# First stage of an attention and feed-forward kernel: the first 512 tokens in halves, another order of loads, copies between statistics

### What does this kernel compute?

```python
xn = layernorm(x)                         # x: (4, 4096, 1024) float32, eps 1e-5
q, k, v = split(xn @ Wqkv.T + bqkv)       # 16 heads of 64
# attention over the 4 sequences at each position, softmax(scale * q k), mask on the first 32 columns
s = attention(q, k, v) @ Wproj.T + bproj
logits = xn @ sel_w.T + sel_b             # 8 logits for each of 1024 outputs
comp = xn @ comp_w.T + comp_b             # 8 components
f = comp taken at the argmax of the logits
out = x + s * silu(f)
```

### What does the change do?

The first token block is multiplied in two halves of 256 tokens for pieces 0 to 2 (three more units, so 99 instead of 96), then the rest of its pieces at 512 tokens. The transposes of tiles 4 to 7 stand after pieces 3, 4, 5 and 5. Loads of tiles 4 to 8 each wait for a weight piece (tile t for piece t-3), and the weight loads start after tile 1 instead of tile 2. TensorE runs 14 matmuls on a zeroed tile at the start, ScalarE takes a square root of a constant ahead of the first tile. VectorE's loop is split: the first half of a tile's statistics, the inverse root of the tile before, the copy of the tile two before, then the second half and the aggregate.

```diff
@@ -24,7 +24,9 @@
 NRING = 8
-NQKV = 96
+NTB = 2
+NP = 3 * NTB
+NQKV = 99
@@ -86,10 +88,26 @@
     return g // 16, g % 16
 
 
+def first_unit(piece, part):
+
+    return part * 3 + piece if piece < 3 else 3 + piece
+
+
 def qkv_unit(c, comp, tb):
-    if c < 2:
-        return tb * 6 + c * 3 + comp
-    return 24 + (c - 2) * 12 + comp * 4 + tb
+
+    piece = c * 3 + comp
+    if c >= NTB:
+        return NP * 4 + 3 + (piece - NP) * 4 + tb
+    return NP * tb + 3 + piece if tb else first_unit(piece, 1)
+
+
+def tiles_behind(tb, piece):
+
+    if tb == 0:
+        at = (3, 4, 5, 5) if NTB == 2 else (3, 4, 5, 6)
+    else:
+        at = (1, 2, 4, 5) if NTB == 2 else (1, 3, 5, 7)
+    return [4 * tb + 4 + i for i in range(4) if at[i] == piece] if tb < 3 else []
 
 
 def build_program():
...
@@ -208,6 +227,8 @@
             nn, rows = rows_of(t)
             if t >= NXT:
                 e.wait_ge(xn_ok, t - NXT + 1)
+            if 4 <= t < NP + 3:
+                e.wait_ge(w_in[t - 3], 16)
             e.dma_start(out=xt[:, t % NXT, :], in_=x_h[nn, rows, :]).then_inc(x_in[t % NXT], 16)
             if t == 3:
                 e.dma_start(out=bt[:], in_=bt_h).then_inc(bt_in, 16)
@@ -263,14 +284,16 @@
                 tr = e.transpose(bank[:, k * 128:(k + 1) * 128], xnb[:, t % 2, k * 128:(k + 1) * 128], ident[:])
             tr.then_inc(tr_pe, 1)
 
-        def qkv_matmuls(c, comp, tb):
-            u, i = qkv_unit(c, comp, tb), c * 3 + comp
+        def unit_matmuls(u, piece, tok, n):
             if u >= 6:
                 e.wait_ge(qkv_out, u - 5)
             for k in range(KC):
-                mm = e.matmul(qkv_bank(u), weight(i)[:, k, :], xnT[:, k, tb * 512:(tb + 1) * 512],
+                mm = e.matmul(qkv_bank(u)[:, 0:n], weight(piece)[:, k, :], xnT[:, k, tok:tok + n],
                               start=(k == 0), stop=(k == KC - 1))
             mm.then_inc(qkv_pe, 1)
+
+        def qkv_matmuls(c, comp, tb):
+            unit_matmuls(qkv_unit(c, comp, tb), c * 3 + comp, tb * 512, 512)
 
         def score_matmuls(j):
             c, n = j // 4, j % 4
@@ -315,23 +338,36 @@
             return mm
 
         e.wait_ge(const_ok, 6)
-        for t in range(4):
-            tile_transposes(t)
+        e.wait_ge(warm_ok, 1)
+        for i in range(14):
+            e.matmul(psum[2][:, 512:1024], ident[:], prod[:, 3, 0:512], start=True, stop=True)
+        tile_transposes(0)
+        tile_transposes(1)
+        e.wait_ge(tr_out, 2)
+        for piece in range(3):
+            weight_wait(piece)
+            unit_matmuls(first_unit(piece, 0), piece, 0, 256)
+        tile_transposes(2)
+        tile_transposes(3)
+        e.wait_ge(tr_out, 4)
+        for piece in range(3):
+            unit_matmuls(first_unit(piece, 1), piece, 256, 256)
         for tb in range(4):
-            e.wait_ge(tr_out, 4 * tb + 4)
-            for i in range(6):
+            if tb:
+                e.wait_ge(tr_out, 4 * tb + 4)
+            for piece in range(0 if tb else 3, NP):
                 if tb == 0:
-                    weight_wait(i)
-                qkv_matmuls(i // 3, i % 3, tb)
-                if tb < 3 and i in (1, 2, 4, 5):
-                    tile_transposes(4 * tb + 4 + (1, 2, 4, 5).index(i))
-        for c in range(2, NC):
+                    weight_wait(piece)
+                qkv_matmuls(piece // 3, piece % 3, tb)
+                for t in tiles_behind(tb, piece):
+                    tile_transposes(t)
+        for c in range(NTB, NC):
             for comp in range(3):
                 weight_wait(c * 3 + comp)
                 for tb in range(4):
                     qkv_matmuls(c, comp, tb)
-                    if (c, comp, tb) == (2, 0, 1):
-                        chunk_scores(0)
+                    if c == NTB and tb == 1 and comp < NTB - 1:
+                        chunk_scores(comp)
                     if (comp, tb) == (1, 2):
                         chunk_scores(c - 1)
         e.wait_ge(qkv_out, NQKV)
@@ -358,13 +394,16 @@
             e.activation(xnb[:, t % 2, :], xt[:, t % NXT, :], AF.Identity, scale=rstd[:, t:t + 1],
                          bias=nmr[:, t:t + 1]).then_inc(xn_ok, 1)
 
-        def qkv_evict(c, comp, tb):
-            u = qkv_unit(c, comp, tb)
+        def unit_evict(u, c, comp, tok, n):
             e.wait_ge(qkv_pe, u + 1)
             if comp < 2 and c >= 3:
                 e.wait_ge(prod_ok, (c - 2) * 4)
-            dst = vT[:, c, tb * 512:(tb + 1) * 512] if comp == 2 else qk[:, c % 3, comp, tb * 512:(tb + 1) * 512]
-            e.activation(dst, qkv_bank(u), AF.Identity, bias=bt[:, c * 3 + comp:c * 3 + comp + 1]).then_inc(qkv_out, 1)
+            dst = vT[:, c, tok:tok + n] if comp == 2 else qk[:, c % 3, comp, tok:tok + n]
+            e.activation(dst, qkv_bank(u)[:, 0:n], AF.Identity,
+                         bias=bt[:, c * 3 + comp:c * 3 + comp + 1]).then_inc(qkv_out, 1)
+
+        def qkv_evict(c, comp, tb):
+            unit_evict(qkv_unit(c, comp, tb), c, comp, tb * 512, 512)
 
         def ffn_evict(h):
             oc, w, half = half_of(h)
@@ -392,20 +431,27 @@
             e.activation(Fg[:, oc, half, :], Fg[:, oc, half, :], AF.Silu).then_inc(fg_ok, 1)
 
         e.wait_ge(const_ok, 6)
+        e.activation(std[:, NT:NT + 1], eps_t[:], AF.Sqrt)
         square_root(0)
         for t in range(4):
             square_root(t + 1)
             normalize(t)
         e.wait_ge(bt_in, 16)
+        for part in range(2):
+            for piece in range(3):
+                unit_evict(first_unit(piece, part), 0, piece, part * 256, 256)
+            if part == 0:
+                square_root(5)
+                normalize(4)
         for tb in range(4):
-            for i in range(6):
-                if tb < 3 and i in (0, 1, 3, 4):
-                    t = 4 * tb + 4 + (0, 1, 3, 4).index(i)
-                    if t + 1 < NT:
-                        square_root(t + 1)
-                    normalize(t)
-                qkv_evict(i // 3, i % 3, tb)
-        for c in range(2, NC):
+            for piece in range(0 if tb else 3, NP):
+                for t in tiles_behind(tb, piece):
+                    if t > 4:
+                        if t + 1 < NT:
+                            square_root(t + 1)
+                        normalize(t)
+                qkv_evict(piece // 3, piece % 3, tb)
+        for c in range(NTB, NC):
             for comp in range(3):
                 for tb in range(4):
                     qkv_evict(c, comp, tb)
@@ -417,15 +463,16 @@
         gate(7, 1)
 
     def vector_program(e):
-        def statistics(t):
+        def statistics(t, part):
             b = bn6[:, t % 2, :]
-            e.wait_ge(x_in[t % NXT], 16 * (t // NXT + 1))
-            if t >= 2:
-                e.wait_ge(var_ok, t - 1)
-            e.bn_stats(b[:, 0:6], xt[:, t % NXT, 0:512]).then_inc(stat_ok, 1)
-            e.bn_stats(b[:, 6:12], xt[:, t % NXT, 512:1024]).then_inc(stat_ok, 1)
-            e.wait_ge(stat_ok, 2 * t + 2)
-            e.bn_aggr(mv[:, t, :], b).then_inc(var_ok, 1)
+            if part == 0:
+                e.wait_ge(x_in[t % NXT], 16 * (t // NXT + 1))
+                if t >= 2:
+                    e.wait_ge(var_ok, t - 1)
+            e.bn_stats(b[:, part * 6:part * 6 + 6], xt[:, t % NXT, part * 512:part * 512 + 512]).then_inc(stat_ok, 1)
+            if part == 1:
+                e.wait_ge(stat_ok, 2 * t + 2)
+                e.bn_aggr(mv[:, t, :], b).then_inc(var_ok, 1)
 
         def inverse_root(t):
             e.wait_ge(std_ok, t + 1)
@@ -527,13 +574,15 @@
             e.tensor_tensor(out=outs[:, p % 2, :], in0=outs[:, p % 2, :], in1=xre[:, p % 8, :],
                             op=ALU.add).then_inc(out_ok, 1)
 
-        for step in range(NT + 3):
-            if step < NT:
-                statistics(step)
-            if 1 <= step <= NT:
-                inverse_root(step - 1)
-            if step >= 3:
-                tile_evict(step - 3)
+        for t in range(NT + 2):
+            if t < NT:
+                statistics(t, 0)
+            if 1 <= t <= NT:
+                inverse_root(t - 1)
+            if t >= 2:
+                tile_evict(t - 2)
+            if t < NT:
+                statistics(t, 1)
         e.wait_ge(bt_in, 16)
         for j in range(32):
             products(j)
@@ -554,6 +603,7 @@
     def gpsimd_program(e):
         e.memset(eps_t[:], 1e-5).then_inc(const_ok, 1)
         e.memset(ident[:], 0.0).then_inc(const_ok, 1)
+        e.memset(prod[:, 3, 0:512], 0.0).then_inc(warm_ok, 1)
         e.memset(Zr[:], 0.0).then_inc(const_ok, 1)
         e.wait_ge(const_ok, 3)
         e.affine_select(out=ident[:], in_=ident[:], compare_op=ALU.not_equal, fill=1.0, base=0,
@@ -562,7 +612,7 @@
         e.memset(Zr[0:64, 30:31], 1.0).then_inc(const_ok, 1)
         e.wait_ge(const_ok, 5)
         e.memset(Zr[64:128, 31:32], 1.0).then_inc(const_ok, 1)
-        e.wait_ge(x_in[2], 16)
+        e.wait_ge(x_in[1], 16)
         for i in range(NPIECE):
```

(3 more changed lines are left out.)

### What did one profiled run look like?

How to read it: one execution, slowest core, us unless ns; L and a number is a source line. 1 busy time by engine, 2 the same in 40 slices (tenths; PEclk the granted TensorE clock), 3 DMA queues, 4 the chain that set the end, 5 groups by cost and what they waited for, 6 DMA issues and landing times.

```text
span 1159.0 us, 14429 instructions; the slowest of 8 cores (1157.6 to 1159.0 us)
## 1 busy us (share of the span) xinstructions
PE 1126.4 (97%) x5376; PEld 511.8 (44%) x5376; DVE 640.0 (55%) x597; ACT 268.5 (23%) x292; POOL 86.0 (7%) x170
## 2 busy tenths in 40 slices
PE   3899999999999999999999999999999999999997
PEld 2444444444444444444444444444444444444443
DVE  5641311367646673766467557656673656355565
ACT  4543333311131113111211221122112211121111
POOL 1010000000000000000000000000000000000000
PEclk9999999999999999999999999999999999999999
DMA  9565222244333343343333334344332225554603
GB/s 238 128 138 100 38 37 37 37 82 74 55 69 59 56 81 56 55 82 60 68 55 63 65 55 80 57 73 64 55 73 37 37 37 118 90 105 76 103 38 109
DMA packets 36436, 85.17 MB, mean 73 GB/s; under 512 B 5520, under 2 KB 5648, under 8 KB 36368
## 3 DMA queue, kind: packets, MB, share of 16 engines
q0 software_dynamic: 23040, 41.95, 25.4%
q1 hardware_dynamic: 13328, 42.29, 13.7%
HBM read 117.52 MB, written 8.65 MB: 109 GB/s over the span
## 4 chain that ended last, share of the span: by engine, by line
PE 96%; DMA 3%; DVE 0%; issue 0%; POOL 0%; ACT 0%; SPq 0%; DVEq 0%; ACTq 0%; POOLq 0%
PE slot L313 81%; PE slot L271 14%; DMA ring<-w 2%; DMA xt<-x 1%; PE aux L281 1%; PE aux L263 0%; POOL ring L574 0%; DVE xnT L439 0%; DVE abuf L523 0%; DVE abuf L527 0%; SPq L211 0%; ACT vA L367 0%; ACT std L352 0%; DVE rstd L432 0%; DVE nmr L434 0%
## 5 line engine op out<-in xcount | busy, mean ns | idle before, releaser
L313 PE MATMUL slot<-xnT,ring 128*128 128x512 bf16 x4096 | 885.2, 379 | 1.0 <-ACT vA L367 1.0
L313 PEld LDWEIGHTS slot<-xnT,ring 128*128 128x128 bf16 x4096 | 400.6, 98 | 484.7 <-issue 1.9
L388 ACT ACTIVATE Cb<-slot,bt 128x1024 bf16<-128x1024 f32 x112 | 124.8, 1114 | 661.7 <-PE slot L313 661.7
L487 DVE SCALAR_TENSOR_TENSOR mask<-slot,bt,Mx 128x1024 uint16<-128x1024 f32 x112 | 143.7, 1283 | 165.7 <-PE slot L313 165.7
L500 DVE COPY_PREDICATED Fg<-mask,Cb 128x1024 bf16<-128x1024 uint16 x112 | 137.4, 1226 | 161.6 <-ACT Cb L388 161.6
L271 PE MATMUL slot<-xnT,ring 128*128 128x512 bf16 x768 | 171.4, 382 | 9.8 <-DVE xnT L439 8.1
L574 POOL DMA_DIRECT2D ring<-w x160 | 84.9, 532 | 1010.9 <-PE slot L313 813.0
L490 DVE SCALAR_TENSOR_TENSOR Mx<-slot,bt,Mx 128x1024 f32<-128x1024 f32 x112 | 143.8, 1284 | 12.8 <-DVE mask L487 1.4
L271 PEld LDWEIGHTS slot<-xnT,ring 128*128 128x128 bf16 x768 | 74.3, 98 | 101.4 <-issue 16.8
L448 DVE TENSOR_TENSOR prod<-qk 128x2048 bf16<-128x2048 bf16 x32 | 37.1, 1220 | 104.4 <-ACT qk L367 99.1
L367 ACT ACTIVATE qk<-slot,bt 128x512 bf16<-128x512 f32 x64 | 43.9, 687 | 75.1 <-PE slot L271 75.1
(11 more groups left out here) (31 smaller groups left out, 116.4 us busy)
## 6 DMA issues: line engine op xcount, KB each, us to landing
ring<-w POOLq DMA_DIRECT2D x160, 256.0 KB, 4.2
abuf<-awgt SPq DMA_DIRECT2D x64, 256.0 KB, 4.4
xt<-x SPq DMA_DIRECT2D x16, 512.0 KB, 9.9
xre<-xf SPq DMA_DIRECT2D x16, 512.0 KB, 10.3
out<-abuf SPq DMA_DIRECT2D x16, 512.0 KB, 3.7
awgt<-Aw SPq DMA_DIRECT2D x8, 32.0 KB, 1.9
bt<-btab SPq DMA_DIRECT2D x1, 80.0 KB, 9.2
```

Of the source, the lines that this page charges most:

```text
L313: mm = e.matmul(ps[:, q * 512:(q + 1) * 512], weight(i)[:, k, :], rows[:, k, tok:tok + 512], start=(k == 0), stop=(k == KC - 1))
L388: e.activation(dst, slot("c", h)[:], AF.Identity, bias=bt[:, col:col + 1]).then_inc(c_out, 1)
L487: e.scalar_tensor_tensor(out=mask[:, n % 2, :], in0=ps[:], scalar=bt[:, col:col + 1], in1=Mx[:, half, :], op0=ALU.add, op1=ALU.is_gt).then ...
```

### How long did it take before?

| | before |
|---|---|
| median of 3 runs (lowest to highest) | 1159.8 us (1159.48 to 1160.04) |
| the profiled execution, its time | 1160.54 us |
| its span, the slowest core (all cores) | 1159.0 us (1157.6 to 1159.0) |
| TensorE matmul busy | 1126.4 us, 97% of the span |
| VectorE / ScalarE / GpSimd busy | 640.0 / 268.5 / 86.0 us |
| chain that ended last | PE 96%, DMA 3% |
| projections of q, k, v (L271), 768 matmuls | 171.4 us busy, idle before them 9.8 us |
| transposes (L263), 128 matmuls | 11.4 us busy, idle before them 15.2 us |

### Did it help?

The edit cost 2.0% of the run time.

The changed kernel takes 1183.62 us (1183.03 to 1184.36) against 1160.04 us of the kernel before in the same series: ratio 1.0205, 95% interval 1.0194 to 1.0217, 23.6 us slower. The direction was forecast, the size was not: 1170.8 us was predicted, with 1177 as the upper end. In some executions the cores of one die run longer at a lower clock; the ratios, and the 1160.9 us of the kernel before that the experiments are measured against, are of the other executions.

A forecast was written before the change was run, and what follows sets the result against it. TensorE has hardly a gap from the projections' third chunk on, so the first stage's end decides, bound by a serial loop per tile. 1159.8 + 9 (second and third block) + 2 (second block's start) = 1170.8 us, range 1163.5 to 1177.

The forecast's parts named there:

- The loop: Per tile in the first stage: copy, second statistics, aggregate, normalization, transposes and hand-offs in series, 3.9 us against 3.45 before.
- The second and third block: From second to fourth block start: about 18.3 us a block, two 36.6, 9 us more than before.
- the start of the second block: End of the first block: second block starts at 42 to 46 us, 2 us later in the likeliest case.
- the late tiles 4 and 5: In the first block: with the loop and the two halves they eat the early start; no size of their own.
- The early start: First matmul: removed wait for tiles 2 and 3 and ScalarE's table load, worth some 5 us at that place.
- the early start would not reach the end: First stage: the gain at the first matmul does not reach the stage's end; the loop per tile eats it.
- The clock term: First units of TensorE: part of the 5.74 us two units take against 3.61 later is removed, some 2 us.
- extra 1.7 and 0.8 us for two tiles of a block: Two of four tiles per block: ScalarE first evicts a unit TensorE starts only after copy or transposes, 1.7 and 0.8 us more.
- The other side of the forecast: Loop stays hidden behind the matmuls, early start and warm clock remain, 5 + 2 us: about 1153 us; chance of faster 0.06.

### Why was the prediction right in direction and half the size?

The main cause of the measured outcome is a serial loop per tile, closed by VectorE's new order together with ScalarE's square root of the next tile ahead of each normalization. It makes about half of the 23.6 us. With the copies between the statistics as the only change to the kernel before, it took 1175.96 us against 1160.9 us, 15 us more, and 11 to 13 us more on the six cores that kept the full clock. In the changed kernel, with the square root moved behind the normalization alone, the time was 1171.79 us instead of 1183.62. The rest, some 11 us, comes from the order of the first token block and of the normalizations: with the tile loads no longer waiting for weight pieces and the statistics whole again, but the halves kept, the kernel still took 1171.81 us; with the transposes of tiles 2 and 3 also put ahead of the half units, 1165.93 us; with the first block whole again and ScalarE's old order, 1158.43 us.

- **The loop was right.** The prediction added up 3.9 us per tile from copy, second statistics, aggregate, square root, normalization and transposes. After the change the copies of two tiles in the second block stand 4.12 us apart, with VectorE, ScalarE and TensorE each waiting for the next. (Before the change a normalization waited for the copy of the tile three back; two tiles lay between, not three.)
- **The second and third block were sized right, partly by luck.** Forecast 36.6 us for both together instead of 27.6 (its terms, 3.92 us a tile and 2.5 a block, add up to 36.4); measured 38.56. The clock is in it with 3.0 us that were not forecast: the first two units of these blocks took 5.01 and 5.16 us, where the same 16 matmuls took 3.61 in the kernel before. The granted clock averaged 0.92 of full there, against 1.00. The waits that the loop makes cost a second time, through the clock. Against that, the last tile of all, behind which no square root stands, took 2.18 us instead of some 4.1.
- **The step that failed is the start of the second block:** "42 to 46 us, 2 us later in the likeliest case", for which the loop, the halves and the late tiles 4 and 5 were named but not added up. The early start came as forecast, at 17.50 us instead of 22.35, but the second block came at 53.64 instead of 40.76, 12.9 us later. About half of that is the loop: with the square root moved behind the normalization alone, the block started at 47.66 us. The other half is the order of the first block: with the statistics whole and the loads free it started at 48.36, with the transposes of tiles 2 and 3 also ahead of the half units at 42.17. In the changed kernel the loss shows in three places. Tile 4 waits for a weight piece before it loads and then shares the DMA engines with six queued pieces; it was issued at 17.95 and kept VectorE waiting for 8.88 us, so the copy of tile 2, behind it in VectorE's program, came at 28.01. TensorE fell to its lower clock in the gap of 8.29 us (granted clock 0.50 from 30 to 35 us) and took 5.80 us for the second halves and one whole unit, behind which the transposes of tile 4 stand, so the copies of tiles 3 and 4 are 7.19 us apart. And from tile 4 to tile 7 the loop ran at 4.09, 4.43 and 4.49 us a tile with nothing to hide it.
- **The late loads are a place where the wait shows, not the cause.** With the load waits taken out and all else as changed, the kernel took 1185.77 us. The tiles came in time, the weight pieces did not: TensorE waited for each of the first three, the third half unit started at 26.16 us, and the transposes of tile 2 stood behind it. With the loop open the loads made no difference either: 1171.79 us with the late ones and the square root moved, 1171.81 with the free ones and the statistics whole.
- **That the early start would not reach the end was right, for one reason more than was given.** The first block needs six weight pieces and its tiles, and the DMA engines were busy for the whole time. With the whole block and the weight loads after tile 1 (DMA share 1.03 from 10 to 40 us), the last piece still started only at 35.68 us, after a wait for its weights, against 36.49 in the kernel before. Work moved ahead of the last load gained next to nothing behind it.
- **The clock term was wrong.** The prediction granted the warm-up some 2 us. The 14 matmuls ended at 9.0 us, the first real matmul began at 17.50, and the 24 matmuls of the first halves took 5.14 us; the granted clock was 0.61 between 10 and 20 us. The Trainium skill (TensorE: Matmul & The Clock Gate, What's actually happening) says that the array has two clocks, 1.2 and 2.4 GHz, and that the lower one is the default, released by activity. The traces agree: with loads free and statistics whole, the granted clock read 0.50 from 25 to 35 us, where matmuls waited for weights, and 1.00 from 60 us on, where they ran with short gaps.
- **One part of the change was not named ahead of the result:** the new list of tiles serves both TensorE and ScalarE, so ScalarE now normalizes a tile at the unit behind which it is transposed, one unit later than before. The forecast's extra 1.7 and 0.8 us for two tiles of a block, in which ScalarE evicts a unit first, have the size that the trace shows: the third tile of a block took 4.68 us and the first 7.43, of which 1.55 are the lower clock, against 4.09. With the same order of TensorE and VectorE and the clock at 1.00, the two blocks took 30.12 us with the late normalizations, on two cores of the run with the transposes of tiles 2 and 3 ahead, and 26.99 with the early ones, in the run with the whole first block: 3.1 us. The kernel with the late normalizations as its only change was not run.
- **The other side of the forecast, 1153 us if the loop stayed hidden,** did not arise. Even with the loop open and the whole first block, the early weights and the warm-up gave 1158.43 us, ratio 0.9978, 2.5 us less than before.

What stays open lies between 1165.93 us, with the transposes of tiles 2 and 3 ahead, and 1158.43, with the whole first block. In the two profiled executions the second block starts 2.9 us apart (42.17 and 39.24); how that divides into the halves and the later transposes of tiles 4 to 7 is not shown. The stretch from there to the fourth block differs by 5.4 us, of which 3.1 are the later normalizations and the other 2.3 go with the lower clock on the slowest core.

### What carries over to other kernels?

When a loop on one engine is reordered, follow one item through all engines' programs, and count how many items lie between an instruction and the one it finally waits for: here a normalization waited for the copy of the tile three back, and after the change for that of the tile just ahead of it, and a square root of the next tile that had been harmless closed the loop. An early start is worth something only if nothing behind it waits for the last load, so look first for what releases the end of the stage. An instruction that waits for memory holds up all that stands behind it in its program: put ready work, such as transposes of tiles already there, ahead of it.

### What did the runs show of the hardware that was not expected?

The warm-up did not last to the work. In the changed kernel its 14 matmuls ended at 9.0 us; the eight transposes at 11.46 us, after 2.45 us of idle TensorE, took 0.61 us, and those at 15.44, after 3.37 us more, took 1.01. In the run with freed loads and whole statistics the transposes came after 4.07 us of idling and took 1.01 us from the first on.

The record of the granted clock is not to be trusted ahead of its first change. In the changed kernel it reads 1.00 from 0 to 10 us, where the 14 warm-up matmuls took 5.97 us, 0.43 each, against 0.22 each later (64 in 13.97 us). In the kernel before it reads 1.00 between 10 and 20 us, where eight transposes take 1.01 us each time, as they do at a recorded half clock. The stretch from 10 to 20 us in the kernel before and in the changed one (length, busy time and count of PE, PEld, DVE, ACT and POOL, granted clock, DMA share, GB/s):

```profile
10.00:20.00 10.00, 4.05 (x32) 3.10 (x32) 9.07 (x25) 7.24 (x10) 4.37 (x8) 1.00 1.01 272
10.00:20.00 10.00, 4.12 (x28) 2.99 (x29) 4.69 (x12) 4.16 (x6) 2.72 (x6) 0.61 1.06 145
```

A full DMA share does not tell how much is moved. In these stretches it is 1.01 and 1.06, but the kernel before, with tiles and weight pieces in flight together, moved 272 GB/s, and the changed one, whose tiles wait for weight pieces, 145.

A tile load of 512 KB that was issued alone behind queued weight pieces took 8.94 us to land; the quickest load of such a tile in the first 60 us of the same run took 3.5 us. The Trainium skill (DMA: Bandwidth & Descriptors, Queues, rings and completion order) says that each DMA engine takes turns between the queues that have work; a late load on another queue is slowed by that, which fits, but no run here shows the turns.
